# Convolution taps as 64 by 64 diagonal blocks in the four quarters of the array

**Profiler page.** One profiled execution on the slowest core, in us unless ns is written; L12 is line 12 of the kernel. 1 busy time (PEld: TensorE's weight loads), 2 busy tenths in 40 slices (PEclk: granted clock), 3 DMA queues, 4 the chain that ended last, 5 costly groups with the idle time before them and its releaser, 6 DMA issues. The chain is left out here.

```text
span 2573.4 us, 30669 instructions
## 1 busy us (share of the span) xinstructions
PE 2265.6 (88%) x8040; PEld 1346.9 (52%) x8040; DVE 1932.4 (75%) x3026; ACT 1680.3 (65%) x3822; POOL 1921.3 (75%) x1045
## 2 busy tenths in 40 slices
PE   5999999999999999999999999999999856259993
PEld 4555555555555555555555555555555435236662
DVE  1888888888888888888888888888888864652222
ACT  5777777777777777777777777777777724012223
POOL 1788888888888887888888888888888870027772
PEclk8999999999999999999999999999999985569997
DMA  6699998999999889989998988998989886315556
GB/s 177 109 157 162 160 162 159 161 163 159 162 160 161 161 161 165 163 160 170 164 160 161 162 162 159 160 163 161 159 159 161 158 133 211 106 29 103 103 100 157
DMA packets 294696, 390.03 MB, mean 152 GB/s; under 512 B 16864, under 2 KB 206560, under 8 KB 294560
## 3 DMA queue, kind: packets, MB, share of 16 engines
q0 software_dynamic: 215760, 257.98, 65.2%
q1 hardware_dynamic: 77280, 130.65, 15.7%
q10 hardware_dynamic: 1584, 0.54, 0.1%
HBM read 124.35 MB, written 34.08 MB: 62 GB/s over the span
## 5 line engine op out<-in xcount | busy, mean ns | idle before, releaser
L1039 POOL TENSOR_TENSOR da<-da,cb 128x1024 f32<-128x1024 f32 x512 | 1385.1, 2705 | 250.1 <-DVE first L943 202.0
L936 DVE TENSOR_TENSOR_SCAN da<-da,pv 128x512 f32<-128x512 f32 x1024 | 1193.9, 1207 | 17.7
L766 PE MATMUL pv<-mv,ut 128*128 128x512 f32 x2048 | 1013.4, 619 | 84.8 <-DVE da L936 84.8
L553 ACT ACTIVATE da<-dl,rate 128x256 f32<-128x256 f32 x2048 | 845.9, 495 | 35.8 <-PE pY L777 31.4
L766 PEld LDWEIGHTS pv<-mv,ut 128*128 128x128 f32 x2048 | 378.6, 194 | 465.7 <-issue 230.3
L930 DVE TENSOR_TENSOR pv<-pv,first 128x16 f32<-128x16 f32 x512 | 90.2, 176 | 231.8 <-PE pv L766 223.5
L660 PEld LDWEIGHTS pp<-xnT,w_in 128*128 128x128 f32 x1024 | 205.7, 201 | 95.8 <-issue 69.4
L660 PE MATMUL pp<-xnT,w_in 128*128 128x256 f32 x1024 | 253.2, 392 | 2.8 <-ACT xnT L449 2.8
L686 PE MATMUL pp<-tmp,wdiag 128*128 128x256 f32 x1024 | 239.5, 381 | 0.0
L1070 POOL DMA_DIRECT2D da<-da x128 | 214.4, 1675 | 28.8 <-DMA da<-da 26.6
L686 PEld LDWEIGHTS pp<-tmp,wdiag 128*128 128x128 f32 x1024 | 191.3, 189 | 77.0 <-issue 54.4
(11 more groups left out here) (153 smaller groups left out, 2467.6 us busy)
## 6 DMA issues: line engine op xcount, KB each, us to landing
da<-da POOLq DMA_DIRECT2D x128, 1024.0 KB, 8.4
cb<-c_rows SPq DMA_DIRECT2D x128, 512.0 KB, 6.1
da<-da POOLq DMA_DIRECT2D x128, 512.0 KB, 5.9
da<-da POOLq DMA_DIRECT2D x128, 256.0 KB, 6.9
xo<-seq SPq DMA_DIRECT2D x32, 256.0 KB, 4.7
seq<-xo SPq DMA_DIRECT2D x32, 256.0 KB, 2.2
w<-in_w SPq DMA_DIRECT2D x16, 512.0 KB, 5.5
x_in<-seq SPq DMA_DIRECT2D x31, 256.0 KB, 2.7
```

The source lines that it names most:

```text
L553: ins_ = act.activation(da[et][:, :, n, :], dl[q][:, et, :].rearrange("p (b t) -> p b t", b=NB), ACT.Exp, scale=rate[c // NC][:, et, n:n + 1])
L766: mm = pe.matmul(pv[u % 2][:, h * HN:(h + 1) * HN, :], ut[q][b][:, et * P:(et + 1) * P], mv[q][b][:, h * HN:(h + 1) * HN, :], start=True, ...
L936: dve.tensor_tensor_scan(a[:, to], a[:, to], v[:, to], 0.0, ALU.mult, ALU.add).then_inc(s["scan_done"], 1)
L1039: pool.tensor_tensor(h, h, cb[:, b, :], ALU.mult).then_inc(s["p_done"], 1)
```

**Timings so far.**

- Median of three runs: 2578.93 us (2574.76 to 2583.45)
- Profiled execution: 2575.18 us, span 2573.4 us
- Granted clock, mean: 0.937
- TensorE (PE) busy: 2265.6 us, 88%
- VectorE (DVE) busy: 1932.4 us, 75%
- ScalarE (ACT) busy: 1680.3 us, 65%
- GpSimd (POOL) busy: 1921.3 us, 75%
- L686, the convolution: 1024 records of 128x256, mean 381 ns

**Computes.**

```python
xz = jnp.einsum('bld,ed->ble', x, in_w)
xb, z = jnp.split(xz, 2, axis=-1)
xc = lax.conv_general_dilated(xb.transpose(0, 2, 1), cw[:, None, :], window_strides=(1,),
        padding=[(D_CONV - 1, 0)], dimension_numbers=('NCH', 'OIH', 'NCH'), feature_group_count=D_INNER)
xb = jax.nn.silu((xc + cb[None, :, None]).transpose(0, 2, 1))
...
v = BETA * v + mi_t
h = dA_t * h + v
y_t = jnp.einsum('ben,bn->be', h, C_t)
```

**Change tried.** Each tile of 128 channels of x is laid out so that its upper and lower 64 rows belong to different tiles of the output; w_in and the taps are permuted for it on the host. One call now makes two tiles of the convolution with 16 matmuls of 64 by 64, each in one quarter of the array: rows 0 to 63 go to the PSUM tile of the first job, rows 64 to 127 to that of the second. Both calls stand in slot 15, and conv_out(0) stands beside conv_out(1) in ScalarE's order, at the end of a chunk.

```diff
@@ -56,6 +56,7 @@
 
 
 P_NORM = 0
+HP = P // 2
 P_CW = P_NORM + DK
 P_CB = P_CW + ET * TAPS
 P_ONE = P_CB + ET
@@ -476,7 +477,7 @@
             def conv_out(i):
                 def f(g, c):
                     slot = job_conv(0, c, i) % 2
-                    act.wait_ge(s["proj_done"], job_conv(g, c, i) + 1)
+                    act.wait_ge(s["proj_done"], job_conv(g, c, 1) + 1)
                     for e in range(2):
                         et = 2 * i + e
                         o = act.activation(t1[:, et, :], pp[slot][:, e, :], ACT.Identity,
@@ -578,11 +579,10 @@
                 for b in range(NB):
                     exps(0, b * (N // NB), (b + 1) * (N // NB))(0, 0)
                     ut_copy(b)(0, 0)
-                for f in (xnT_scale, halo_front, xb_copy(0), xb_copy(1), halo_keep, conv_out(0)):
+                for f in (xnT_scale, halo_front, xb_copy(0), xb_copy(1), halo_keep, conv_out(0), conv_out(1)):
                     f(1, 1)
 
-            items = [("front", conv_out(1)),
-                     ("own", exps(1, 0, N)),
+            items = [("own", exps(1, 0, N)),
                      ("own", z_silu(0)),
                      ("own", z_silu(1)),
                      ("back", seed(2)),
@@ -615,7 +615,8 @@
                      ("front", ut_copy(3)),
                      ("own", seed(1)),
                      ("front", exps(0, 10, N)),
-                     ("pre", conv_out(0))]
+                     ("pre", conv_out(0)),
+                     ("pre", conv_out(1))]
 
             def main(g, c):
                 for kind, f in items:
@@ -672,21 +673,27 @@
                     project(slot, c % 2, 2 * i * P)
                 return f
 
-            def conv(et):
+            def conv(e):
+
+
                 def f(g, c):
-                    i, e = divmod(et, 2)
-                    slot = job_conv(0, c, i) % 2
                     if starts_layer(c):
-                        pe.wait_ge(s["diag_set"], ET * TAPS * (c // NC) + TAPS * (et + 1))
+                        pe.wait_ge(s["diag_set"], ET * TAPS * (c // NC) + 2 * TAPS * (e + 1))
                     if e == 0:
-                        ring(job_conv(g, c, i), 2 + slot)
+                        ring(job_conv(g, c, 1), 2 + job_conv(0, c, 1) % 2)
                         pe.wait_ge(s["halo_done"], g + 1)
-                        pe.wait_ge(s["proj_read"], job_x(g, c, i) + 1)
+                    pe.wait_ge(s["proj_read"], job_x(g, c, e) + 1)
+                    take_waits(pe, s["waited_pe"])
                     for k in range(TAPS):
-                        mm = pe.matmul(pp[slot][:, e, :], wdiag[:, et, k, :], xb[:, et, k:k + TC],
-                                       start=(k == 0), stop=(k == TAPS - 1))
-                    if e == 1:
-                        mm.then_inc(s["proj_done"], 1)
+                        for half in range(2):
+                            m, t = half * HP, 2 * e + half
+                            for i in range(2):
+                                r = i * HP
+                                mm = pe.matmul(pp[job_conv(0, c, i) % 2][m:m + HP, e, :],
+                                               wdiag[r:r + HP, t, k, r:r + HP], xb[r:r + HP, t, k:k + TC],
+                                               start=(k == 0), stop=(k == TAPS - 1))
+                                if e and half and k == TAPS - 1:
+                                    mm.then_inc(s["proj_done"], 1)
                 return f
 
             def z_part(i):
@@ -800,18 +807,17 @@
                 return f
 
             def front(g, c):
-                for f in (x_transpose, x_part(0), x_part(1), conv(0), conv(1), conv(2), conv(3), x_proj, dt_proj,
+                for f in (x_transpose, x_part(0), x_part(1), conv(0), conv(1), x_proj, dt_proj,
                           b_transpose):
                     f(g, c)
                 pe.wait_ge(s["carry_loaded"], 16 * (2 * NB))
                 pe.wait_ge(s["padded"], 2 * NB)
                 for b in range(NB):
                     u_block(b)(g, c)
-                for f in (x_transpose, x_part(0), x_part(1), conv(0), conv(1), conv(2)):
+                for f in (x_transpose, x_part(0), x_part(1), conv(0), conv(1)):
                     f(g + 1, 1)
 
-            items = [(0, "front", conv(3)),
-                     (0, "back", n_sum(1)),
+            items = [(0, "back", n_sum(1)),
                      (2, "own", z_part(0)),
                      (3, "own", z_part(1)),
                      (4, "back", n_sum(2)),
@@ -829,9 +835,8 @@
                      (13, "pre", x_part(1)),
                      (13, "front", u_block(2)),
                      (14, "front", u_block(3)),
-                     (14, "pre", conv(0)),
-                     (15, "pre", conv(1)),
-                     (15, "pre", conv(2))]
+                     (15, "pre", conv(0)),
+                     (15, "pre", conv(1))]
 
             def main(g, c):
                 table = slots(items, g, c)
@@ -1616,6 +1621,12 @@
 
         return w.reshape(w.shape[0], -1, P, w.shape[2]).transpose(0, 2, 1, 3)
 
+    def by_rows(w):
+
+        return w.reshape((NL, 2, 2, 2, HP) + w.shape[2:]).swapaxes(1, 3).swapaxes(1, 2).reshape(w.shape)
+
+    w_in = a["L0_attn_in_proj_w"]
+    w_in = np.concatenate((by_rows(w_in[:, :E]), w_in[:, E:]), axis=1)
     x_proj = a["L0_attn_x_proj_w"].transpose(0, 2, 1)
     w_xp = np.zeros((NL, E, DBC), np.float32)
     for to, part in ((0, 0), (B_ROW, R), (DT_ROW, 0), (C_ROW, R + N)):
@@ -1627,7 +1638,7 @@
     one = np.zeros((NL, P, 1), np.float32)
     one[:, [R, DT_ROW + R], :] = 1.0
     per_channel = [a["L0_attn_norm_w"].reshape(NL, DK, P).transpose(0, 2, 1),
-                   a["L0_attn_conv_w"].reshape(NL, ET, P, TAPS).transpose(0, 2, 1, 3).reshape(NL, P, -1)]
+                   by_rows(a["L0_attn_conv_w"]).reshape(NL, ET, P, TAPS).transpose(0, 2, 1, 3).reshape(NL, P, -1)]
     per_channel += [a["L0_attn_conv_b"].reshape(NL, ET, P).transpose(0, 2, 1), one,
                     a["L0_attn_Dp"].reshape(NL, ET, P).transpose(0, 2, 1)]
 
@@ -1642,7 +1653,7 @@
     place[:, :, 1] = np.arange(P)[:, None]
     arrays = {
         "x": a["L0_attn_x"][0],
-        "w_in": tiles(a["L0_attn_in_proj_w"].transpose(0, 2, 1)),
+        "w_in": tiles(w_in.transpose(0, 2, 1)),
         "w_out": tiles(a["L0_attn_out_w"].transpose(0, 2, 1)),
         "w_xp": tiles(w_xp),
         "w_dt": w_dt,
```

**Predicted.** The scan loop was taken as the bound, VectorE waiting for TensorE's v at chunk turns; additions up to 3.0 us earlier, less about 1 us given back, left about 2.3 us in 31 chunks, about 70 us: 2505 us, range 2465 to 2590.

**Outcome.** New time over old: 1.0079, so slower.

The changed kernel takes 2600.51 us (median of five runs, 2594.02 to 2603.87) against 2578.93 us (median of five as well, 2574.76 to 2583.45): a ratio of 1.0079, 95% interval 1.0059 to 1.0099. It is slower. The profiled execution spans 2598.7 us (2573.4 before) at a mean granted clock of 0.926 (0.937).

A forecast was written before the change was run, and what follows sets the result against it.

The forecast's parts named there:

- Its own terms: Per chunk: additions up to 3.0 us earlier, about 1 us given back, leaving about 2.3 us in each of 31 chunks.
- four quarters of 64 by 64 run at once: TensorE's convolution: all four quarters overlap, 16 beats, about 3.5 us a chunk, 3.3 us less; held likelier than row groups only.
- the first addition of the next chunk comes 1.7 us earlier: VectorE at the turn of a chunk: first addition 1.7 us earlier, second and third 3.0 us, from slot 15's 3.6 us.
- VectorE's 198.8 us of waiting for v: VectorE's loss to pv over 28 chunks, 198.8 us, given beside its idling at the turn of a chunk during the convolution.
- about 1 us is given back: Quarter and eighth additions by DMA, two units apart, get less time, costing about 1 us of each chunk's gain.
- The strongest way to the other side: TensorE column groups don't overlap, 64 loads and switches cost more: 7.5 us a chunk, 2601 us; slower overall 0.20.
- The value of 70 us: Whole kernel: about 2.3 us gained in each of 31 chunks, about 70 us, giving 2505 us; faster 0.68.

**Why the prediction was wrong.**

The prediction was 2505 us, faster; measured were 2600.51 us, slower by 0.79%. (Its own terms, 2.3 us less in each of 31 chunks, give 2508 us.)

The main cause: in each chunk the third stage of a chain of DMA additions sets when TensorE goes on, and the change didn't make it earlier. The sum over tile 2 waits in TensorE's order behind unit 4 for 256 KB of additions, and in the kernel as it is these land only behind the 1024 KB of the next tile, which GpSimd issues 6.5 us after VectorE's addition for unit 15, the last of the chunk. Counted from that addition, the 256 KB are there after 18.21 us before the change and 18.31 us after it, and the sum starts after 18.33 and 18.36 us, whatever TensorE saved. The saved time became idle time of TensorE there, 2.5 us a chunk instead of 0.3, and behind it the granted clock fell to 0.5 more often (123 us against 68 us over 27 chunks), so the eight records of x_proj behind it took 2.80 us on average instead of 1.93. The first made the gain zero, the second made it a loss. Three measurements show it. With that sum taken out of the way, behind unit 5, the changed kernel took 2528.38 us. With ten extra matmuls in the wait, which do nothing useful, it took 2570.21 us, 30 us less, though the sum started no earlier (18.58 us). With the 256 KB issued ahead of the 1024 KB they landed after 13.09 us, and it took 2556.67 us.

Point by point:

- That four quarters of 64 by 64 run at once, 16 beats of 0.21 us: right. 64 records of 378 ns each span 3.69 us. The Trainium skill, page "TensorE: Matmul & The Clock Gate", section "Part 3: Packing small matmuls — row/col tiling", says that matmuls on different tiles of the array run concurrently; the trace agrees, with 3.69 us for 64 records that one after the other would take about 13.5 us (an estimate from the 0.21 us a record of before).
- That the first addition of the next chunk comes 1.7 us earlier, the second and third 3.0 us: the direction was right, the size too large. Measured were 1.2 us, 2.1 us and 1.8 us. The step from unit 15 to unit 0 went from 5.17 to 3.98 us and the next from 4.31 to 3.41 us.
- That VectorE's 198.8 us of waiting for v is the convolution's: only about half of it. Of 7.3 us a chunk, 3.6 us stood ahead of units 0 and 1, behind the convolution, and 3.1 us ahead of units 5 and 6, behind the sum over tile 2 and x_proj. After the change these are 1.5 us and 4.4 us.
- That about 1 us is given back because the quarter and eighth additions have less time: this step failed. The place was right, the size was not. The steps from unit 1 to unit 5 grew by 0.26, 1.33, -0.04 and 1.69 us, 3.2 us together, more than the 2.1 us won. The last is this wait with its low clock; the 1.33 us is VectorE's, see below. The prediction took the wait for a tail of about 1 us, when it was a second limit within 0.5 us of the first: TensorE already waited 38.9 us in all for such additions before the change, 23.1 us of it ahead of this sum and in 17 of 27 chunks, and that wait was not in the sum of terms.
- The clock was in no term. Before the change x_proj ran at 1.93 us behind a short wait; a longer wait changed the price of work that the change never touches: it took over 3 us in 13 of 27 chunks, and in none before. The Trainium skill, page "TensorE: Matmul & The Clock Gate", section "Part 1: The HAM clock gate (the "warmup" mystery)", says that an idle array falls back to the half rate; in one chunk here the granted clock was 0.50 behind 4.37 us of idle time, and eight records that span 1.89 us at full clock took 3.62.
- The strongest way to the other side, column groups that don't overlap at 2601 us, named nearly the measured time with a mechanism that did not occur.
- The value of 70 us: with the sum behind unit 5 in both kernels the old convolution takes 2599.58 us and the new one 2528.38 us, 71 us apart. That the number fits is in part luck, since the path is another. The prediction had the gain come to VectorE at the turn of the chunk; there it is 2.1 us, and VectorE loses 1.7 us of it again by unit 3. What remains comes through ScalarE: x_proj needs the convolution's result behind ScalarE's silu, waits for it in both of these kernels (in 26 and 25 of 27 chunks), and starts 17.06 us after the addition of unit 15 instead of 19.33. That is 2.3 us, as much as a chunk is shorter. In the kernel before, this result and the 256 KB both came in just before TensorE went on, so taking either one alone out of the way won nothing: with the sum moved and the old convolution kept the time rose by 24 us.

VectorE's small product of the boundary (435 ns on average from 200 to 2200 us, 287 before) is a real cost of the change, but not the main cause here: the steps of units 1 to 3 have slack as long as TensorE waits for the DMA. It came onto the path only once the 256 KB were ahead, where its mean was 627 ns.

What stays open: with the convolution stretched to its old length, all behind unit 15, the kernel took 2599.37 us and not the 2580 us expected. TensorE then waited for the 256 KB in 2 of 27 chunks only; x_proj started 0.8 us later than before the change, behind ScalarE's silu. That this accounts for all of the 0.6 us a chunk is a reading of the traces, not shown by a run.

**What to carry to other kernels.**

When an engine is relieved, look on its in-order queue for the next wait on something it does not control, and compare absolute times from a common event: if the next wait ends at the same distance from that event, the gain is idle time. A wait that ends last only by half a microsecond already is a limit and belongs in the sum. Look for every input that is due at that moment: before the change the DMA's and ScalarE's were within 1 us of each other there, and making one of them earlier gained nothing. Idle time on TensorE can cost twice, since the work behind it may run at half the clock (2.80 us instead of 1.93 for x_proj). Putting x_proj and a unit ahead of the wait was worth 72 us in the changed kernel, where the faster operation alone lost 22; in the kernel before, the same move cost 24 us.

**What the runs showed of the hardware.**

Ten extra float32 matmuls in a chunk, whose result is of no use, made the kernel 30 us faster, by keeping TensorE busy through a wait.

DMA additions that GpSimd issues move in the order of issue to this extent: 256 KB issued 0.8 us behind 1024 KB landed after 9.9 us, and after 5.5 us when issued ahead of them. Behind the 1024 KB they landed 18.3 us after the addition of unit 15 (means of 27 chunks: 18.28, 18.31 and 18.37), whether issued at 8.55, 11.10 or 13.03 us.

VectorE's 128x16 product with both inputs in SBUF takes 0.18 us, but when it starts within a GpSimd multiply it ends with it, in the kernel after in all 103 such cases to within 0.17 us. The timeline of the kernel after:

```profile
1298.36 2.86 POOL L1044 TENSOR_TENSOR da<-da,cb 128x1024 f32<-128x1024 f32 x1
1298.79 2.48 DVE L948 TENSOR_TENSOR first<-a,da 128x16 f32<-128x16 f32 x1
```

GpSimd's multiply ends at 1301.22, VectorE's product at 1301.27. All 72 products over 0.6 us in the kernel after end within 0.06 us of such a multiply's end. The Trainium skill, page "SBUF — State Buffer", section "Who interferes with whom", states that a VectorE instruction with two SBUF inputs contends with a GpSimd instruction that reads SBUF, and the trace agrees. The product's mean from 200 to 2200 us is 272 to 317 ns in the three kernels whose convolution has the old length and 435 to 627 ns in the five with the short one. With the shorter turn of the chunk VectorE comes to this product before GpSimd is through; that this is why it rose is read from the traces, no run changed it alone.
